# The last four units of an attention kernel: another order for transposes, products and results, with two low halves on VectorE

**Profiler page.** How to read it: one execution, slowest core, us unless ns; L and a number is a source line. 1 busy time by engine, 2 the same in 40 slices (tenths; PEclk the granted TensorE clock), 3 DMA queues, 4 the chain that set the end, 5 groups by cost and what they waited for, 6 DMA issues and landing times.

```text
span 135.8 us, 3847 instructions
## 1 busy us (share of the span) xinstructions
PE 123.1 (91%) x1377; PEld 99.2 (73%) x1377; DVE 107.9 (79%) x368; ACT 111.0 (82%) x182; POOL 110.3 (81%) x106
## 2 busy tenths in 40 slices
PE   5959988899795899999999999999999999996980
PEld 5959766678485677777687877877788778885970
DVE  0699999999694779998995994995995987892652
ACT  4079899989987789999959989999989899999300
POOL 4287649999989999999999969887898859999400
PEclk9986999999999999999999999999999999999999
DMA  4999004199985799999999999899999999999825
GB/s 123 235 309 323 0 0 77 32 172 195 140 145 103 148 128 232 190 127 242 179 151 196 194 108 231 154 126 223 183 124 229 231 134 228 195 145 196 235 82 154
DMA packets 76402, 22.47 MB, mean 165 GB/s; under 512 B 67872, under 2 KB 76064, under 8 KB 76384
## 3 DMA queue, kind: packets, MB, share of 16 engines
q1 hardware_dynamic: 75488, 21.64, 89.3%
q10 hardware_dynamic: 896, 0.59, 1.6%
HBM read 3.35 MB, written 2.10 MB: 40 GB/s over the span
## 4 chain that ended last, share of the span: by engine, by line
PE 53%; POOL 19%; DVE 11%; issue 7%; ACT 5%; DMA 3%; DVEq 0%; POOLq 0%; ACTq 0%
POOL e_split L354 10%; PE banks L915 4%; PE banks L916 4%; PE banks L920 4%; PE banks L997 4%; PE banks L996 4%; PE banks L998 4%; PE banks L1020 3%; PE banks L1029 3%; PE banks L1021 3%; PE banks L835 3%; DMA x_sb<-x_dram 3%; PE banks L865 2%; PE banks L864 2%; POOL x_sb L369 2%
## 5 line engine op out<-in xcount | busy, mean ns | idle before, releaser
L354 POOL TENSOR_TENSOR e_split<-e,e_split 128x1024 f16<-128x1024 f32 (+1 forms) x35 | 72.2, 2076 | 6.8 <-ACT e L533 6.5
L751 DVE TENSOR_REDUCE nmax<-banks 128x1 f32<-128x1024 f32 (+7 forms) x32 | 22.9, 750 | 7.9 <-PE banks L999 7.9
L533 ACT ACTIVATE e_split<-banks,nbias,amax 128x1024 f16<-128x1024 f32 (+7 forms) x32 | 25.4, 842 | 4.6 <-DVE nbias L755 4.4
L533 ACT ACTIVATE e<-banks,nbias,amax 128x1024 f32<-128x1024 f32 (+7 forms) x32 | 25.5, 850 | 0.0
L634 DVE BATCH_NORM_STATS2 fst<-e 128x6 f32<-128x512 f32 x32 | 20.4, 680 | 1.8 <-ACT e L447 1.8
L1020 PE MATMUL banks<-u_hi,eT 128*128 128x129 f16 x144 | 19.6, 220 | 0.3 <-DVE x_sb L770 0.3
L1021 PE MATMUL banks<-u_lo,eT 128*128 128x128 f16 x144 | 19.6, 219 | 0.0
L447 ACT ACTIVATE e<-banks 128x512 f32<-128x512 f32 x32 | 17.3, 596 | 0.7 <-PE banks L865 0.7
L455 ACT ACTIVATE e_split<-e 128x1024 f16<-128x1024 f32 x16 | 17.0, 1061 | 0.4
L915 PE MATMUL banks<-w_hi,eT 128*128 128x128 f16 x112 | 15.5, 219 | 1.0 <-DVE x_sb L646 1.0
L997 PE MATMUL banks<-xT_lo,qT_hi 128*128 128x512 f16 (+3 forms) x48 | 15.6, 326 | 0.0
(11 more groups left out here) (164 smaller groups left out, 308.5 us busy)
## 6 DMA issues: line engine op xcount, KB each, us to landing
x_sb<-x_dram SPq DMA_DIRECT2D x4, 256.0 KB, 5.0
x_sb<-x_dram SPq DMA_DIRECT2D x2, 512.0 KB, 7.3
eT<-e_split SPq DMA_TRANSPOSE x64, 3.4
out_dram<-x_sb SPq DMA_DIRECT2D x4, 256.0 KB, 2.7
w_sb<-w_dram SPq DMA_DIRECT2D x1, 775.0 KB, 8.1
out_dram<-x_sb SPq DMA_DIRECT2D x1, 512.0 KB, 3.5
w_sb<-w_dram SPq DMA_DIRECT2D x1, 256.0 KB, 5.6
lora_sb<-lora_dram ACTq DMA_DIRECT2D x1, 192.0 KB, 4.6
```

What stands on the lines that cost most here:

```text
L354: nc.gpsimd.tensor_tensor(e_split[:, buf, 1, 0:width(k)], e32[:, buf, 0:width(k)], e_split[:, buf, 0, 0:width(k)], ALU.subtract).then_inc( ...
L533: last = nc.scalar.activation(to[:, P * first:P * (first + i + 1)], scores_of(a, first, i + 1), ACT.Exp, bias=nbias[:, a % S_BUFS, s:s + 1 ...
L751: seq.mark(nc.vector.tensor_reduce(nmax[:, k % S_BUFS, s:s + 1], scores_of(k, first, i + 1), axis=AXX, op=ALU.max, negate=True))
```

**Timings so far.**

- time, median of 3 runs: 137.29 us (137.19 to 137.31)
- time of the profiled execution: 137.76 us
- its span: 135.8 us
- PE busy: 123.1 us (91%)
- DVE busy: 107.9 us (79%)
- ACT busy: 111.0 us (82%)
- POOL busy: 110.3 us (81%)
- granted TensorE clock, mean: 0.985

**Reference program.**

```python
def _L0_attn_ref(x, W_attn, W_proj, lora_attn_A, lora_attn_B, lora_proj_A, lora_proj_B, bn_gamma, bn_beta):
    Wm_attn = W_attn + (lora_attn_A @ lora_attn_B).reshape(W_attn.shape)
    xa = jnp.einsum('btc,dc->btd', x, Wm_attn)
    xa = (xa - xa.mean(axis=(0, 1))) * jax.lax.rsqrt(xa.var(axis=(0, 1)) + EPS) * bn_gamma + bn_beta
    q, k, v = jnp.split(xa, 3, axis=-1)
    att = jnp.einsum('btc,bsc->bts', q, k) * scale
    att = jax.nn.softmax(jnp.where(causal[None, :, :], att, -jnp.inf), axis=-1)
    y = jnp.einsum('bts,bsc->btc', att, v)
    y = jnp.einsum('btc,dc->btd', y, W_proj)
    Wm_proj = W_proj + (lora_proj_A @ lora_proj_B).reshape(W_proj.shape)
    return jnp.einsum('btc,dc->btd', y, Wm_proj)

xn = _layernorm(x, axis=-1)
x = x + _L0_attn_ref(xn, ...) + _L0_ffn_ref(xn, ...)   # ffn: h = gelu(xn W_fc), layer norm, W_proj
```

**Change tried.** TensorE transposes the high halves of units 16 and 17 first, then begins unit 14's products; after the high products of that unit's first tile come the low transposes of unit 16 and the high ones of unit 18, then the rest of unit 14, the low transposes of units 17 and 18, and the products of units 16, 17, 15, 18. The products of units 16 and 17 go to the two banks that held unit 16's transposes, so the last two units wait for rows finished two steps further back. VectorE instead of GpSimd makes the low halves of units 17 and 18, into a buffer of their own. GpSimd's eight bias additions stand behind units 0, 1, 2, 4, 6, 8, 10, 11 instead of every second one from 0 to 14. The last stores are cut in other pieces.

```diff
@@ -40,7 +40,7 @@
 NF = NT // 2
 NK = NF + NU
 BY_DMA = NU - 3
-BACK_ORDER = list(range(BY_DMA - 1)) + list(range(BY_DMA, NU)) + [BY_DMA - 1]
+BACK_ORDER = list(range(BY_DMA - 1)) + [BY_DMA, BY_DMA + 1, BY_DMA - 1, BY_DMA + 2]
 TILES_BEFORE = [sum(len(UNITS[a]) for a in BACK_ORDER[:at]) for at in range(NU + 1)]
 S_BUFS = 3
 E_BUFS = 4
@@ -65,8 +65,9 @@
           + [("att", a) for a in range(11, NU)])
 RING_FROM = STREAM.index(("qu", 0))
 RING_AT = {item: at - RING_FROM for at, item in enumerate(STREAM)}
-STORES = {3: [(4, 4)], 4: [(0, 4)], 8: [(8, 8)], 12: [(20, 4)], 16: [(16, 4)], 18: [(24, 2)]}
-ACT_STORES = {17: [(26, 3), (30, 2)], 18: [(29, 1)]}
+STORES = {3: [(4, 4)], 4: [(0, 4)], 8: [(8, 8)], 12: [(20, 4)], 16: [(16, 4)], 17: [(24, 3)]}
+ACT_STORES = {17: [(28, 4)], 18: [(27, 1)]}
+BIAS_BEHIND = {NF + a: g for g, a in enumerate((0, 1, 2, 4, 6, 8, 10, 11))}
 WARM_UP = 10
 
 
@@ -154,6 +155,7 @@
         nmax = sb("nmax", [P, S_BUFS, 2])
         nbias = sb("nbias", [P, S_BUFS, 2])
         rinv = sb("rinv", [P, 4])
+        e_last = sb("e_last", [P, 2, HC * P], F16)
 
         banks = ctx.enter_context(nc.psum_tensor("banks", [P, 8, 512], F32))
 
@@ -194,6 +196,7 @@
         thi_mm, tlo_mm, thi_done, tlo_done = sem("thi_mm"), sem("tlo_mm"), sem("thi_done"), sem("tlo_done")
         used_done, fin_done = sem("used_done"), sem("fin_done")
         out_done = sem("out_done")
+        elast_done = sem("elast_done")
 
         block = ctx.enter_context(nc.Block())
 
@@ -256,6 +259,8 @@
 
         def back_bank(at):
 
+            if at in (NK - 4, NK - 3):
+                return 2 * slot_of("att", BY_DMA) + at - (NK - 4)
             return 6 + at % 2
 
         def half_bank(k, part):
@@ -369,7 +374,7 @@
                 nc.gpsimd.tensor_tensor(x_sb[:, bass.ds(GT * g, GT), :], x_sb[:, bass.ds(GT * g, GT), :], bias4[:],
                                         ALU.add).then_inc(badd_done, 1)
 
-            for k in range(NK):
+            for k in range(NK - 2):
                 split_low(k)
                 if k == 3:
 
@@ -406,8 +411,8 @@
                                             base=0, pattern=[[-1, P]], channel_multiplier=1).then_inc(consts, 1)
                     nc.gpsimd.affine_select(out=ident_h[:], in_=ident_h[:], compare_op=ALU.not_equal, fill=1.0,
                                             base=0, pattern=[[-1, P]], channel_multiplier=1).then_inc(consts, 1)
-                if NF <= k < NF + 2 * NG and k % 2 == 0:
-                    bias_add((k - NF) // 2)
+                if k in BIAS_BEHIND:
+                    bias_add(BIAS_BEHIND[k])
 
 
         @block.scalar
@@ -770,6 +775,13 @@
                     nc.vector.scalar_tensor_tensor(row, pv[s][:, 0:C], rinv[:, 2 * (at % 2) + s:2 * (at % 2) + s + 1], row,
                                                    ALU.mult, ALU.add).then_inc(fin_done, 1)
 
+            def last_low(a):
+
+                j, n = a - BY_DMA - 1, width(NF + a)
+                dve.wait_ge(exp_done, a + 1)
+                nc.vector.tensor_tensor(e_last[:, j, 0:n], e32[:, (NF + a) % E_BUFS, 0:n], e_split[:, (NF + a) % E_BUFS, 0, 0:n],
+                                        ALU.subtract).then_inc(elast_done, 1)
+
             def low_across(a):
 
                 k, n = NF + a, width(NF + a)
@@ -810,10 +822,12 @@
                     u_low(k)
                 else:
                     lows = k
+            last_low(BY_DMA + 1)
+            last_low(BY_DMA + 2)
             low_across(BY_DMA)
+            low_across(BY_DMA + 1)
             back(NK - AHEAD)
-            for a in range(BY_DMA + 1, NU):
-                low_across(a)
+            low_across(BY_DMA + 2)
             for k in range(NK - AHEAD + 1, NK):
                 back(k)
 
@@ -999,15 +1013,17 @@
                     last = mm(scores_of(k, first + i, 1), ident_bf[:], mask_bf[:], start=False, stop=True, skip_group_check=True)
                 last.then_inc(s_done, 1)
 
-            def attend_values(at):
+            def attend_values(at, between=lambda: None):
 
                 k = BACK_ORDER[at]
                 buf = (NF + k) % ET_BUFS
                 if at < 2:
                     pe.wait_ge(ffin_done, 2 * (NF + at - 1))
                     pe.wait_ge(ucol_done, 1)
+                elif at < NU - 2:
+                    pe.wait_ge(fin_done, TILES_BEFORE[at - 1])
                 else:
-                    pe.wait_ge(fin_done, TILES_BEFORE[at - 1])
+                    pe.wait_ge(fin_done, TILES_BEFORE[at - 3])
                 pe.wait_ge(ulo_done, max(QT * b + i for b, i in UNITS[k]) // GT + 1)
                 if k < BY_DMA:
                     pe.wait_ge(eT_hi_in[buf], landed(NF + k))
@@ -1020,6 +1036,7 @@
                         mm(to, eT[:, buf, 0, first + j, :], u_hi[:, n, 0:SUM_COL], start=(j == 0), stop=False)
                         mm(to[:, 0:C], eT[:, buf, 0, first + j, :], u_lo[:, n, :], start=False, stop=False)
                     if s == 0:
+                        between()
                         if k < BY_DMA:
                             pe.wait_ge(eT_lo_in[buf], landed(NF + k))
                         else:
@@ -1029,14 +1046,30 @@
                         last = mm(to, eT[:, buf, 1, first + j, :], u_hi[:, n, 0:SUM_COL], start=False, stop=(j == i))
                 last.then_inc(used_done, 1)
 
-            def across(a):
+            def high_across(a):
 
                 buf = (NF + a) % E_BUFS
-                for part, ready, count, done in ((0, exp_done, a + 1, thi_mm), (1, elo_done, NF + a + 1, tlo_mm)):
-                    pe.wait_ge(ready, count)
-                    for n in range(width(NF + a) // P):
-                        last = nc.tensor.transpose(half_bank(a, part)[:, tokens(n)], e_split[:, buf, part, tokens(n)], ident_h[:])
-                    last.then_inc(done, 1)
+                pe.wait_ge(exp_done, a + 1)
+                for n in range(width(NF + a) // P):
+                    last = nc.tensor.transpose(half_bank(a, 0)[:, tokens(n)], e_split[:, buf, 0, tokens(n)], ident_h[:])
+                last.then_inc(thi_mm, 1)
+
+            def low_across(a):
+
+                if a == BY_DMA:
+                    pe.wait_ge(elo_done, NF + a + 1)
+                    low = e_split[:, (NF + a) % E_BUFS, 1, :]
+                else:
+                    pe.wait_ge(elast_done, a - BY_DMA)
+                    low = e_last[:, a - BY_DMA - 1, :]
+                for n in range(width(NF + a) // P):
+                    last = nc.tensor.transpose(half_bank(a, 1)[:, tokens(n)], low[:, tokens(n)], ident_h[:])
+                last.then_inc(tlo_mm, 1)
+
+            def lows_across_and_last_high():
+
+                low_across(BY_DMA)
+                high_across(BY_DMA + 2)
 
             def back(k):
 
@@ -1068,10 +1101,11 @@
                 else:
                     queries(k)
                     values(k)
-            across(BY_DMA)
-            back(NK - AHEAD)
-            for a in range(BY_DMA + 1, NU):
-                across(a)
+            high_across(BY_DMA)
+            high_across(BY_DMA + 1)
+            attend_values(BY_DMA - 2, between=lows_across_and_last_high)
+            low_across(BY_DMA + 1)
+            low_across(BY_DMA + 2)
             for k in range(NK - AHEAD + 1, NK):
                 back(k)
```

**Predicted.** In the last 12 us GpSimd's low halves, then TensorE, then the last result and its store were taken to bound the kernel; -1.4 - 0.5 - 0.3 + 0.2 = -2.0 us, from 137.29 to 135.3 us, range 134.7 to 136.2 us.

**After the run.** Change in run time: -0.6%.

The kernel after takes 136.48 us (median of 20 runs, 135.81 to 137.71), the kernel before 137.43 us (20 runs, 137.07 to 137.83): 0.95 us less, ratio 0.994 (95% interval 0.9922 to 0.9958). It is faster, but the gain is 0.95 us where 2.0 us were forecast, and the time lies outside the stated range of 134.7 to 136.2 us.

What follows compares the result with a forecast made beforehand.

Steps and rivals of the forecast that it cites:

- the two waits: TensorE's 1.4 us for unit 16's low half and 0.5 us for a bank should both go, together 1.9 us.
- the last unit's single tile: At the end, one tile instead of two saves about 0.3 us of the 0.61 us addition and its reciprocal.
- a fuller store queue: ScalarE's queue at the end: 256 KB issued just before the last 64 KB give back 0.2 us.
- the bias additions: Two of 1.28 us leave GpSimd's last stretch, so unit 16's low half is ready near 124.1 instead of 124.85 us.
- VectorE's two subtractions: Slower side: over 2 us each, they delay unit 16's products, time about 137.7 us; chance of slower 0.04.

Runs made afterwards that it cites:

- both repairs: The kernel after with its last stores cut to leave 320 KB and unit 13's low half issued before unit 14's high half: 135.93 us, ratio 0.9882.
- earlier stores: The kernel after with its last stores cut so that 320 KB instead of 512 KB are left for the last two results: 136.12 us, ratio 0.9892.

**Why the prediction was wrong in its size.**

**What the change did.** A low half is the float16 remainder of a unit's exponentials, made by a subtraction; TensorE cannot end the unit's products without it. Before, TensorE stood waiting 1.4 us for the low half of unit 16, ready at 124.84 us, and later 0.5 us for a bank that VectorE had to free. After the change both waits are gone, and TensorE issues without a gap from 122.62 us to its last products at 130.11 us. This is the main cause of the gain: from the low products of unit 13 to the end of its last product of all, TensorE takes 7.89 us instead of 9.79 us, 1.90 us less. Two parts of the change carry it. With TensorE's new order, the two further banks and the new stores, but all low halves on GpSimd, the kernel took 137.17 us against 137.54 us before, since TensorE then waited 0.7 us for unit 18's low half, ready at 126.72 us. With the two low halves on VectorE as well, and the bias additions still at their old places, it took 136.39 us against 137.46 us, the whole gain. VectorE's low halves without the new order were not tried, nor were the banks or the single last tile by themselves.

**The step that failed: the sum of what is given back.** The forecast took 1.4 and 0.5 us off for the two waits and 0.3 us for the last unit's single tile, and gave back 0.2 us for a fuller store queue and nothing for DMA transposes. The measured difference is 0.95 us instead of 2.0 us. From the profiles of the two kernels, counted from ScalarE's last exponential (124.66 us before, 124.34 us after), in us:

| part | forecast | measured |
|---|---|---|
| until TensorE takes up unit 13's low half (122.53 before, 122.62 after) | 0 | +0.41 |
| from there to the end of TensorE's last product (132.32, 130.51) | -1.9 | -1.90 |
| from there to the end of the last addition (133.24, 131.20) | -0.3 | -0.23 |
| from there to the span's end (135.8, 134.4) | +0.2 | +0.64 |
| sum | -2.0 | -1.08 |

So the gains came as forecast but for 0.07 us. The terms that failed are the two on the other side: the store tail was taken too small, and the transposes by DMA were put at nothing.

- *The store tail, 0.64 us and not 0.2 us.* The forecast looked at the 256 KB ahead of the last 64 KB in ScalarE's queue. Another 192 KB are issued by SyncE at the same time, and the same DMA engines move them. In both kernels 512 KB belong to the last two results. But before, these results are ready 1.69 us apart (131.55 and 133.24 us), and most of the first 320 KB are moved when the second comes; the last 192 KB then run for themselves. After, they are 0.46 us apart (130.74 and 131.20 us), and all 512 KB are still to be moved at the last addition: 1.8 us at about 290 GB/s without a pause. The last 64 KB land 2.7 us after issue instead of 2.2 us, and the tail is 3.20 us instead of 2.56 us. With the stores cut so that 320 KB are left for the last two results, the tail was 2.47 us and the last 64 KB landed in 2.0 us; with the same stores and two transposes exchanged as well it was 2.79 us. A store's time is thus a part that is always there and a part that goes with the bytes in front of it. The Trainium skill, page "DMA: Bandwidth & Descriptors", section "Anatomy of one DMA — SWDGE (gpsimd) path", splits a transfer of GpSimd's path into some 2 us fixed and a share by its own bytes; these stores are issued by ScalarE and SyncE, and their 2.0 us for 64 KB agree with the fixed part.
- *A wait for a DMA transpose on the path, 0.41 us and not nothing.* TensorE waited 0.6 us for the low half of unit 13, issued at 118.51 us and landed at 122.58 us. GpSimd had made it at 115.90 us, 1.4 us sooner than before, to no use: SyncE issues one transpose about every 1.38 us, in a fixed order, and the high half of unit 14 stood in front of it. Faster GpSimd work did not speed up a queue that was already full. The transfer itself was there within 0.1 us of the time before; TensorE was ready for it 0.31 us sooner, as this whole execution ran ahead. Before, a wait at this place cost nothing, since the longer wait for GpSimd came behind it. That the moved bias additions do not make it is shown by the two kernels that have them at their old places: TensorE waited there 0.7 and 0.8 us for it. With the two transposes exchanged, TensorE had no wait left in the profiled execution, and the stage from the last exponential to the last addition was 6.49 us instead of 6.86 us; in the medians 136.15 us against 136.48 us does not tell this from nothing.

The single last tile gave 0.23 us and not 0.3 us: its reciprocal and addition take 0.16 and 0.35 us where two tiles took 0.23 and 0.61 us, but VectorE was still adding unit 15's two tiles, until 130.74 us, when TensorE's last product ended at 130.51 us. The three shortfalls, 0.44, 0.41 and 0.07 us, are 0.92 of the 1.05 us between forecast and result. The last 0.13 us lie between the two profiled executions and the medians, and are not explained.

**A reason that was half wrong: the bias additions.** The forecast let them carry a part of closing the wait. GpSimd did follow ScalarE as expected: unit 16's low half was ready at 123.94 us where 124.1 us was said. But TensorE had other work until 124.56 us in any case. With the additions back at their old places the low half was ready at 124.55 us, no wait for GpSimd came back, and the time was 136.39 us. Alone, in the kernel before, the same move gave 0.42 us (137.04 against 137.46 us), since there TensorE had nothing else to do. Two ways to close one wait do not add. Where the two transposes are exchanged TensorE reaches unit 16's low transposes at 123.90 us, and there the low half at 124.55 us would be late by some 0.65 us (an estimate, not tried).

**What held.** The mechanism by which the waits close, and its size. VectorE's two subtractions, for which the forecast feared over 2 us each and a slower kernel, took 1.31 us together, and TensorE waited for nothing behind them.

**What stays open.** The 20 times of the kernel after spread over 1.9 us (135.81 to 137.71), those of before, measured beside them, over 0.8 us (137.07 to 137.83); but elsewhere single runs of the kernel before reached 138.93 and 138.84 us. In each of the eight profiles about one DMA transpose in seven holds SyncE's queue for longer, up to 2.4 us, at nearly the same places of the stream; the last of these long ones falls in the last six. In the kernel with both repairs, profiled at 136.08 us, it held the queue for 2.11 us, and TensorE waited 0.9 us for the transpose of unit 14's low half. Where TensorE no longer waits for GpSimd, a late stream reaches it; that this makes the spread is argued from a few profiles and was not tried.

**What to carry to other kernels.**

When a wait closes, look at what the engine will wait for next, and take its time from the row and not from the work of the maker: here the transposes' queue, one issue each 1.38 us, was already the second limit, and kept what an earlier producer gave from reaching TensorE. Cost the end of a kernel by all bytes that are still to be moved when the last result is ready, beside the one store that is looked at: bringing the last two results closer together, 1.69 us to 0.46 us, made the tail longer with the same bytes. And where two edits aim at one wait, count it once.

**What the runs showed of the hardware.**

- A DMA transpose of a low or high half (a 128x1024 float16 tile) holds SyncE's queue for 1.28 us in most cases, and the next starts 1.38 us after it. It recurs in all eight profiles that one in about seven is held longer, mostly 1.7 to 2.3 us, at nearly the same places of the stream. Of the last six transposes, one was held for 2.06 to 2.16 us in four of the kernels (the kernel before, the one with earlier stores, the one with new bias places alone, the one with both repairs) and for 1.44 to 1.92 us in the other four. The cause was not found.
- Stores of 512 KB from two queues ran at about 290 GB/s together. A last store of 64 KB landed in 2.7 us behind them, and in 2.0 to 2.3 us where fewer bytes were left.
- One subtraction with a 128x512 float32 input and a float16 output took GpSimd 1.16 us and VectorE 0.70 us.
